# Last expert layer of a six-layer fp32 model: routing and scatter of rows in two halves of four tiles

### What does this kernel compute?

```python
def _L1_ffn_ref(hidden_states, ...):
    ...
    ln2 = _layernorm(hidden_after_attn, ln2_weight, ln2_bias).reshape(-1, H_)
    T = ln2.shape[0]
    logits = ln2 @ router_weight.T
    probs = jax.nn.softmax(logits, axis=-1)
    top_p, top_i = jax.lax.top_k(probs, TOP_K)
    cap = int(np.ceil(T * TOP_K / E * CAP_FACTOR))
    exp_idx = top_i.reshape(-1)
    gate = top_p.reshape(-1).astype(dtype)
    tok = jnp.repeat(jnp.arange(T), TOP_K)
    onehot = jax.nn.one_hot(exp_idx, E, dtype=jnp.int32)
    pos = (jnp.cumsum(onehot, axis=0) * onehot).sum(-1) - 1
    keep = pos < cap
    pos_c = jnp.where(keep, pos, cap)
    buf = jnp.zeros((E, cap + 1, H_), dtype)
    buf = buf.at[exp_idx, pos_c].add(ln2[tok] * keep[:, None].astype(dtype))
    h1 = jax.nn.gelu(jnp.einsum('ech,efh->ecf', buf, moe_w1))
    h2 = jnp.einsum('ecf,ehf->ech', h1, moe_w2)
    out_ent = h2[exp_idx, pos_c] * (gate * keep.astype(dtype))[:, None]
    moe_out = jnp.zeros((T, H_), dtype).at[tok].add(out_ent)
    return hidden_after_attn + moe_out.reshape(S_, B_, H_)
```

### What does the change do?

Choices, counts, ranks, slots and scatters are done for tiles 0 to 3 first and then for tiles 4 to 7. The logits' semaphore is now raised twice, after the logits of tile 3 and after those of tile 7, and the routing of the first half waits for the first. Each operation of VectorE, ScalarE and TensorE in the routing is issued twice, over 64 instead of 128 elements per partition (and over 4 instead of 8 where it has one for each tile). On VectorE all of the first half stands ahead of all of the second. On TensorE the ranks of both halves stand behind the logits of all tiles, and on ScalarE both halves' exponentials stand behind the normalisation and transposes of all tiles. The number of scatters stays 16, each of 128 rows; the experts' loop is the same.

```diff
@@ -2135,7 +2135,7 @@
             moments_ready, hN_ready = shared_as("moments_ready", 2 * TILES), shared_as("hN_ready", TILES)
             third_rstd = shared_as("rstd_ready", TILES)
             third_ready, sT_done, sT_ready = (signal(f"moe_{n}", TILES) for n in ("normed", "sT_done", "sT_ready"))
-            logits_done = signal("moe_logits_done", 1)
+            logits_done = signal("moe_logits_done", 2)
             nT_done, hT_ready = shared_as("nT_done", PAIRS), shared_as("hT_ready", PAIRS)
             q_done, k_done, v_done = shared_as("q_done", PAIRS), shared_as("qk_done", PAIRS), shared_as("v_done", TILES)
             qm_ready, kT_ready = shared_as("qbd_ready", PAIRS), shared_as("kT_ready", PAIRS)
@@ -2334,7 +2334,9 @@
                     output(c)
                 for c in range(TILES):
                     third_transposes(c)
-                    if c > 0:
+                    if c == TILES // 2:
+                        logits(c - 1).then_inc(logits_done, 1)
+                    elif c > 0:
                         logits(c - 1)
                     if c + AHEAD < TILES:
                         output(c + AHEAD)
@@ -2481,14 +2483,15 @@
                     chain.link(eng.bn_stats(stats[:, c], tokA[:, c]))
                     eng.bn_aggr(moments[:, c], stats[:, c]).then_inc(moments_ready, 1)
 
-            def routed(eng):
-                eng.wait_ge(logits_done, since(logits_done) + 1)
+            def routed(eng, halves):
+                eng.wait_ge(logits_done, since(logits_done) + halves)
 
             return (dict(sp=sp, pool_early=pool_early, pool=pool, pe=pe, act=act, dve_early=dve_early, dve=dve),
                     (normed, bank[:, 0:TILES, 0:E], routed))
 
         def experts_top2(L, tok, made, ln2, up_free, down_free):
             normed, logits, routed = made
+            HALVES = [slice(0, TILES // 2), slice(TILES // 2, TILES)]
 
 
 
@@ -2535,7 +2538,7 @@
             shifted_ready = sem(f"{L}_shifted_ready")
             exp_done = sem(f"{L}_exp_done")
             chosen_ready = sem(f"{L}_chosen_ready")
-            ranks_done = signal("moe_ranks_done", 1)
+            ranks_done = signal("moe_ranks_done", 2)
             slot_ready = sem(f"{L}_slot_ready")
             scattered = signal("moe_scattered", 16 * 2 * TILES)
             in_loaded = signal("moe_in_loaded", 16 * E)
@@ -2585,16 +2588,18 @@
                     load(e)
 
             def pool(eng):
-                routed(eng)
+                routed(eng, 1)
                 for t in counted:
                     eng.memset(t[:, 0:4], 0.0).then_inc(tables_ready, 1)
                 eng.wait_ge(zeroed, 80)
-                for i in range(2):
-                    eng.wait_ge(slot_ready, i + 1)
-                    for c in range(TILES):
-                        eng.indirect_dma_start(scr_in, bass.IndirectOffsetOnAxis(ap=slot_to[i][:, c:c + 1], axis=0),
-                                               normed[:, c], None, bounds_check=ROWS_E - 1,
-                                               oob_is_err=False).then_inc(scattered, 16)
+                for half in range(2):
+                    for i in range(2):
+                        eng.wait_ge(slot_ready, 2 * half + i + 1)
+                        for c in range(TILES)[HALVES[half]]:
+                            eng.indirect_dma_start(scr_in,
+                                                   bass.IndirectOffsetOnAxis(ap=slot_to[i][:, c:c + 1], axis=0),
+                                                   normed[:, c], None, bounds_check=ROWS_E - 1,
+                                                   oob_is_err=False).then_inc(scattered, 16)
 
                 eng.wait_ge(out_filled, 16)
                 for n in range(E):
@@ -2607,11 +2612,14 @@
                                                oob_is_err=False, compute_op=ALU.add).then_inc(out_added, 16)
 
             def pe(eng):
-                eng.wait_ge(chosen_ready, 1)
-                own, before_own = (t.rearrange("p c e -> p (c e)") for t in (chosen, counted[3][:, 3:3 + TILES]))
-                ranks = bank[:, 1, 0:TILES * E]
-                eng.matmul(ranks, const("before"), own, start=True, stop=False)
-                eng.matmul(ranks, const("ones"), before_own, start=False, stop=True).then_inc(ranks_done, 1)
+                for half in range(2):
+                    eng.wait_ge(chosen_ready, half + 1)
+                    lo = HALVES[half].start
+                    own, before_own = (t.rearrange("p c e -> p (c e)")
+                                       for t in (chosen[:, HALVES[half]], counted[3][:, 3 + lo:3 + lo + TILES // 2]))
+                    ranks = bank[:, 1, 0:TILES // 2 * E]
+                    eng.matmul(ranks, const("before"), own, start=True, stop=False)
+                    eng.matmul(ranks, const("ones"), before_own, start=False, stop=True).then_inc(ranks_done, 1)
 
                 def transpose_in(e, first=False):
                     eng.wait_ge(in_loaded, since(in_loaded) + 16 * e + 16)
@@ -2666,10 +2674,12 @@
                     transpose_out(e)
 
             def act(eng):
-                eng.wait_ge(shifted_ready, 1)
-                eng.activation(probs, probs_kept, ACT.Exp).then_inc(exp_done, 1)
-                eng.wait_ge(top_ready, 1)
-                eng.activation(top[:], best[:], ACT.Exp).then_inc(exp_done, 1)
+                for half in range(2):
+                    own = HALVES[half]
+                    eng.wait_ge(shifted_ready, half + 1)
+                    eng.activation(probs[:, own], probs_kept[:, own], ACT.Exp).then_inc(exp_done, 1)
+                    eng.wait_ge(top_ready, half + 1)
+                    eng.activation(top[:, own], best[:, own], ACT.Exp).then_inc(exp_done, 1)
 
                 def gelu(e, first=False):
                     for i in range(2):
@@ -2688,53 +2698,68 @@
                 setup_ready(eng, L)
 
                 def over_experts(v):
-                    return v.unsqueeze(2).broadcast_to([P, TILES, E])
+                    return v.unsqueeze(2).broadcast_to([P, TILES // 2, E])
 
                 def over_tiles(v):
-                    return v.unsqueeze(1).broadcast_to([P, TILES, E])
+                    return v.unsqueeze(1).broadcast_to([P, TILES // 2, E])
+
+                def choose(half):
+                    own = HALVES[half]
+                    routed(eng, half + 1)
+                    left, kept, top_at, higher = scratch[:, own], probs_kept[:, own], best[:, own], raised[:, own]
+                    chain.link(eng.tensor_reduce(top_at, logits[:, own], AX.X, ALU.max))
+                    eng.tensor_tensor(kept, logits[:, own], over_experts(top_at), ALU.subtract) \
+                       .then_inc(shifted_ready, 1)
+                    eng.wait_ge(shifted_ready, half + 1)
+                    chain.link(eng.tensor_scalar(left, kept, 0.0, None, ALU.is_equal))
+                    for i in range(2):
+                        chain.link(eng.tensor_tensor(left, left, over_tiles(const("countdown")), ALU.mult))
+                        chosen_by = slot_f[i][:, own]
+                        chain.link(eng.tensor_reduce(chosen_by, left, AX.X, ALU.max))
+                        chain.link(eng.tensor_tensor(onehot[i][:, own], left, over_experts(chosen_by), ALU.is_equal))
+                        if i == 0:
+                            chain.link(eng.tensor_copy(normed[:, own, FIRST], chosen_by))
+                            chain.link(eng.scalar_tensor_tensor(higher, onehot[0][:, own], MASKED, kept, ALU.mult,
+                                                                ALU.add))
+                            eng.tensor_reduce(top_at, higher, AX.X, ALU.max).then_inc(top_ready, 1)
+                            eng.wait_ge(top_ready, half + 1)
+                            chain.link(eng.tensor_tensor(left, higher, over_experts(top_at), ALU.is_equal))
+                    if half == 0:
+                        eng.wait_ge(tables_ready, 4)
+                    chain.link(eng.tensor_tensor(chosen[:, own], onehot[0][:, own], onehot[1][:, own], ALU.add))
+                    lo, hi = 4 + own.start, 4 + own.stop
+                    for i in range(3):
+                        d = 1 << i
+                        t = eng.tensor_tensor(counted[i + 1][:, lo:hi], counted[i][:, lo:hi],
+                                              counted[i][:, lo - d:hi - d], ALU.add)
+                        if i < 2:
+                            chain.link(t)
+                    t.then_inc(chosen_ready, 1)
+
+                def slots(half):
+                    own = HALVES[half]
+                    eng.wait_ge(exp_done, 2 * half + 2)
+                    chain.link(eng.tensor_reduce(inverse[:, own], probs[:, own], AX.X, ALU.add))
+                    chain.link(eng.reciprocal(inverse[:, own], inverse[:, own]))
+                    eng.tensor_copy(normed[:, own, GATE], inverse[:, own])
```

(53 more changed lines are left out.)

### What does the profiler show before the change?

The page is one execution under the profiler, slowest core; times in us unless marked ns, Lnnn a source line. Parts: engine busy times, 40 slices in busy tenths (PEclk is TensorE's granted clock), DMA queues, the critical chain, the costliest instruction groups (busy, mean ns, idle before and its releaser), DMA issues.

```text
span 1173.8 us, 31359 instructions
## 1 busy us (share of the span) xinstructions
PE 1022.4 (87%) x12936; PEld 806.8 (69%) x12937; DVE 628.4 (54%) x1262; ACT 467.3 (40%) x1352; POOL 234.3 (20%) x522
## 2 busy tenths in 40 slices
PE   6999999979988789999699999998999958625994
PEld 5777777667767666666477777776878746524993
DVE  3777777635666613222277777773424345632441
ACT  3655565555655401111265565562332224420110
POOL 2211211221121120000142111110000020143553
PEclk9999999987988769999799999999999978766997
DMA  7111111199102211012521111105200044002221
GB/s 205 46 39 38 47 38 44 32 272 376 36 2 74 55 50 36 27 31 64 189 69 38 47 38 43 42 20 196 93 2 2 2 151 139 3 23 86 45 49 25
DMA packets 56467, 82.50 MB, mean 70 GB/s; under 512 B 9476, under 2 KB 38047, under 8 KB 56048
## 3 DMA queue, kind: packets, MB, share of 16 engines
q1 hardware_dynamic: 49760, 69.07, 19.4%
q0 software_dynamic: 6576, 11.54, 4.0%
HBM read 69.06 MB, written 13.44 MB: 70 GB/s over the span
## 4 chain that ended last, share of the span: by engine, by line
PE 70%; DVE 8%; issue 6%; DMA 5%; POOL 4%; ACT 4%; SPq 2%; POOLq 0%; DVEq 0%; ACTq 0%
PE bank L439 10%; PE bank L451 9%; PE bank L475 5%; PE bank L1898 5%; PE bank L1608 5%; PE bank L1626 4%; PE bank L465 3%; PE bank L527 3%; DMA out<-work,L1m_token 3%; PE bank L1903 2%; PE bank L1956 2%; POOL out L2605 2%; PE bank L1035 1%; PE bank L504 1%; PE bank L407 1%
## 5 line engine op out<-in xcount | busy, mean ns | idle before, releaser
L606 ACT ACTIVATE big<-bank,softmax_max 128x257 f32<-128x257 f32 x256 | 120.0, 482 | 111.2 <-DVE softmax_max L689 111.2
L439 PE MATMUL bank<-big,xw 128*128 128x256 f32 x512 | 140.7, 399 | 1.7 <-DMA big<-in_ctxT 1.7
L451 PE MATMUL bank<-xw,big 128*128 128x256 f32 x512 | 124.0, 385 | 0.0
L695 DVE COPY big<-bank 128x512 f32<-128x512 f32 x128 | 88.5, 691 | 51.8 <-PE bank L475 51.7
L439 PEld LDWEIGHTS bank<-big,xw 128*128 128x128 f32 x512 | 89.7, 194 | 33.1 <-issue 22.8
L451 PEld LDWEIGHTS bank<-xw,big 128*128 128x128 f32 x512 | 92.6, 190 | 14.2 <-issue 2.8
L336 POOL TENSOR_TENSOR big<-big,last_masks 128x8 f32<-128x8 f32 x64 | 15.8, 246 | 332.3 <-DVE big L721 332.3
L475 PE MATMUL bank<-consts,big 128*128 128x128 f32 x512 | 80.4, 280 | 1.8 <-DVE big L695 1.2
L721 DVE TENSOR_TENSOR big<-big,softmax_inverse 128x1028 f32<-128x1028 f32 x64 | 78.6, 1229 | 2.2
L689 DVE TENSOR_REDUCE softmax_max<-bank 128x4 f32<-128x1028 f32 x64 | 78.0, 1219 | 3.0 <-PE bank L465 3.0
L475 PEld LDWEIGHTS bank<-consts,big 128*128 128x128 f32 x512 | 58.5, 140 | 28.7 <-DVE big L695 20.7
(11 more groups left out here) (333 smaller groups left out, 1953.2 us busy)
## 6 DMA issues: line engine op xcount, KB each, us to landing
big<-in_ctxT SPq DMA_DIRECT2D x64, 257.0 KB, 2.8
big<-in_L_ffn_w SPq DMA_DIRECT2D x16, 1024.0 KB, 19.0
big<-in_L_ffn_w1T SPq DMA_DIRECT2D x8, 1024.0 KB, 13.6
big<-in_L_ffn_w2T SPq DMA_DIRECT2D x8, 1024.0 KB, 12.0
work<-row_slots SPq DMA_DIRECT2D x16, 162.5 KB, 2.4
row_slots<-zeros POOLq DMA_DIRECT2D x2, 1280.0 KB, 18.9
big<-in_L_attn_Wkv SPq DMA_DIRECT2D x1, 2048.0 KB, 11.5
scratch_in<-zeros POOLq DMA_DIRECT2D x2, 960.0 KB, 8.7
```

The costliest lines, as they stand in the source:

```text
L439: t = eng.matmul(bank_k[:, m], wk[:, k, m * P:(m + 1) * P], ctxT[b % 2][:, k, 0:2 * P], start=k == 0, stop=k == DK - 1)
L451: t = eng.matmul(bank_v[:, c], ctxT[b % 2][:, k, c * P:(c + 1) * P], wv[:, k], start=k == 0, stop=k == DK - 1)
L606: t = eng.activation(probs[b % 2][:, r], bank_s[:, r], ACT.Exp, bias=neg_max[:, b % 2, r:r + 1], accum_out=row_sum[:, b % 2, r:r + 1])
L695: eng.tensor_copy(probsT[:, c], bank_pT).then_inc(pT_ready, 1)
```

### What were the times without the change?

| | |
|---|---|
| median of 3 runs | 1174.83 us (1172.72 to 1183.89) |
| profiled execution | 1175.52 us, span 1173.8 us |
| mean granted TensorE clock of the span | 0.923 |
| busy share of the span | PE 87%, PEld 69%, DVE 54%, ACT 40%, POOL 20% |
| the chain that ended last, by engine | PE 70%, DVE 8%, issue 6%, DMA 5%, POOL 4%, ACT 4%, SPq 2% |

### Faster or slower?

Change in run time: -0.65%.

| | before | after |
|---|---|---|
| median of 20 runs | 1176.34 us (1172.4 to 1184.23) | 1169.44 us (1166.25 to 1173.56) |
| profiled execution, its span | 1175.52 us, 1173.8 us | 1169.61 us, 1167.9 us |
| mean granted TensorE clock | 0.923 | 0.926 |

The ratio is 0.9935, with a 95% interval of 0.9921 to 0.995: the kernel became faster by 0.5 to 0.8%. The two medians lie 6.9 us apart, the ratio of 0.9935 stands for 7.6 us. The lines of the kernel after have moved: L2698 is now L2758, L2613 is L2621, L2595 is L2599 and L2577 is L2580.

What follows compares the result with a forecast made beforehand. GpSimd's issue of 16 scatters (20.3 us) was taken as the longest part, so the gain is its earlier start: 5.1 us overlap plus 0.9 and 0.6 from halved operations, first scatter 6.5 us earlier; 1174.8 - 6.4 = 1168.4 us, range 1166 to 1172.

Steps and rivals of the forecast that it cites:

- What bounds the stage: Between last logits and experts' loop: GpSimd's issue of 16 scatters, 20.3 us, is longest and stays; only its start moves.
- The overlap with the last logits: VectorE's routing of the first half starts at about 1030.6, behind its own last reduction, 5.1 us earlier.
- The halved operations: Routing operations over 64 elements take 0.23 us instead of 0.29, saving 0.9 us up to the ranks and 0.6 behind.
- TensorE and ScalarE in their program order: Ranks behind the last logits (1035.6) and ScalarE free at 1034.4, choices ready at 1035.4: neither costs more than some tenths.
- The second half hidden: VectorE has the second half's slots at about 1045.5, while GpSimd's first eight scatters last until 1049.1.
- The way to the other side: VectorE's work slows GpSimd's scatters to 1.7 us and delays the second half: gain gone, about 1175.5 us; no separate chance.
- shift as a block: Everything behind the last scatter (about 1058.2), TensorE's cold start included, moves earlier together; the loop stays paced by GpSimd's adds.

### Why was the prediction right?

The forecast was 1168.4 us, in 1166 to 1172; the kernel took 1169.44 us. It was reached from 1174.8 us, the median of three runs of the kernel before, less 6.4 us; over 20 runs that kernel took 1176.34 us, and the medians lie 6.9 us apart. So the sum started 1.5 us low and took off 0.5 us too little, and part of its closeness is luck; what was forecast well is the gain. The main cause is that GpSimd's first scatter starts 6.58 us earlier, at 1038.80 instead of 1045.38 us, in front of 16 scatters that take 1.28 us each before and after.

- **What bounds the stage.** The forecast said that the issue of the 16 scatters stays and only their start moves. From first to last scatter it was 19.36 us before and 19.39 after. With the first half routed as early as in the changed kernel, but the scatters held back until all slots were there, the kernel took 1.0012 of the time before (0.9991 to 1.0033): the whole gain was gone. So the start of the scatters carries the gain, and not the early routing as such.
- **The overlap with the last logits, 5.1 us.** VectorE was forecast to start at 1030.6 and started at 1030.40, against 1035.73 before, because what held it was the wait of 5.18 us for the logits of the last tile. With only that wait put back, the first scatter came 8.3 us behind the last logits, in both profiles of that kernel, instead of 3.24: 5.07 us of the 6.53 us that this stretch became shorter. In time the same kernel was 1.3 us over the changed one in one set of runs and 6.7 us in the other, so the size of this term rests on the stretch and not on the times.
- **The halved operations, 1.5 us.** The forecast interpolated 0.23 us for 64 elements between rows of 0.29 and 0.18 us; the rows after show 0.22 to 0.23. With the wait put back and nothing else, the stretch was 8.3 us against 9.77 us before: 1.46 us, where 1.5 us was forecast (0.9 up to the ranks, 0.6 behind them).
- **TensorE and ScalarE in their program order.** The ranks stand behind the last logits on TensorE. The forecast had the choices ready at 1035.4, just before TensorE is free at 1035.6. They were ready at 1035.12, the ranks started at 1035.40, and VectorE waited 0.80 us for them against 0.60 before. The order cost some tenths, as forecast.
- **The second half hidden.** Forecast at 1045.5, the last slots came at 1045.74, well before the ninth scatter at 1049.22. With neither half's chain hidden, the first scatter came 16.17 us behind the last logits and the kernel took 1.0034 of the time before (1.001 to 1.0059).
- **The way to the other side.** The forecast's case against itself was that VectorE's work beside the scatters slows GpSimd: at 1.7 us from one scatter to the next, instead of 1.28, the gain would be gone and the time 1175.5 us. Its own numbers give 1175.1 (16 times 0.42 us on 1168.4), and VectorE was at work beside the first six scatters only, so that by an estimate (6 times 0.42 us) about 2.5 us could have been lost in this way. Those that ran beside it took 0.97 to 0.99 us (1.15 the first, as before), those after it 0.97 to 0.98. The Trainium skill, page "SBUF — State Buffer", section "SBUF: two separate sides", says that GpSimd can't write the descriptors of its DMAs while VectorE runs a two-port performance mode. No such slowing shows here, with VectorE at fp32 operations of 64 elements, most of them with two inputs or a reduction. Whether any of them ran in such a mode the traces do not tell, so this is no test of that rule.

**The step that was off, though the sum held:** the forecast let everything behind the scatters, the cold start of TensorE included, shift as a block. From the last scatter (1064.74 before, 1058.19 after) to the first add it took 18.49 us after, against 17.45 before. The first up projection on TensorE and the first add, before:

```profile
1071.25 4.15 PE L2632 MATMUL bank<-work,big 128*128 128x160 f32 x16 [0.89 <-DVE work L2744]
1082.19 1.50 POOL L2605 DMA_INDIRECT out<-work,L1m_token  x1 [16.47 <-DVE work L2768]
```

and after:

```profile
1064.69 4.63 PE L2640 MATMUL bank<-work,big 128*128 128x160 f32 x16 [0.89 <-DVE work L2769]
1076.68 1.50 POOL L2610 DMA_INDIRECT out<-work,L1m_token  x1 [17.52 <-DVE work L2793]
```

The windows of the loop's start show the granted clock as the number ahead of the last two. Before:

```profile
1073.00:1074.00 1.00, 1.00 (x5) 1.00 (x5) 0.91 (x1) 0.21 (x1) 0.00 (x0) 0.50 0.38 124
1074.00:1075.00 1.00, 1.00 (x7) 1.00 (x6) 0.00 (x0) 0.22 (x1) 0.00 (x0) 0.62 0.10 35
1075.00:1076.00 1.00, 1.00 (x11) 1.00 (x11) 0.22 (x1) 0.44 (x1) 0.00 (x0) 1.00 1.03 350
```

and after:

```profile
1067.50:1068.50 1.00, 1.00 (x5) 1.00 (x5) 0.00 (x0) 0.16 (x1) 0.00 (x0) 0.50 0.17 57
1068.50:1069.50 1.00, 1.00 (x7) 0.96 (x6) 0.00 (x0) 0.14 (x1) 0.00 (x0) 0.50 1.05 349
1069.50:1070.50 1.00, 1.00 (x7) 1.00 (x6) 0.54 (x2) 0.29 (x1) 0.00 (x0) 0.57 1.04 346
```

The granted clock was 0.5, which is 1.2 GHz, until about 1074.8 before and 1070.4 after, worked out from the means 0.62 and 0.57; the projection took 4.15 and 4.63 us. The difference comes and goes with the execution. Over the profiles of kernels with this same loop it took 4.15, 4.24 and 4.32 us in three and 4.63 to 4.64 us in four, and the stretch from the last scatter to the first add was 17.4 to 17.5 us in the three with the shorter one, two of them variants of the new program, and 18.2 to 18.5 in the four others; the variant that waits for all logits had 18.18 us in one profile and 17.44 in the other. The Trainium skill, page "TensorE: Matmul & The Clock Gate", section "What's actually happening", calls the number of matmuls that run cold variable from run to run of one kernel; these profiles agree. With TensorE kept at work until the loop by extra matmuls, its first projection took 2.44 us, but it then waited 1.48 us for the rows of the second expert, and the ratio stayed at 0.9935 (0.991 to 0.996). That wait belongs to this one profile: the load of those rows was issued 0.34 us later than in the changed kernel and took 3.3 us to land, against 2.2 to 2.5 us in the seven others. What the cold start costs when the load lands in its usual time is therefore open. Behind the first add the loop is no fixed block either: from the first to the last add it took 83.49 us before and 83.09 after, but 85.66 in the second profile of the very same changed kernel.

**What stays open.** The ratio 0.9935 is 7.6 us of 1176.34 (the medians differ by 6.9), the scatters' start explains 6.5, and the profiled spans differ by 5.9. The interval, 5.9 to 9.3 us, holds the 6.5. But with the wait for the last logits put back the kernel took 0.9955 and 0.9969 of the time before where 0.999 was worked out, the first of them outside its interval, though its stretches around the routing were as worked out. In that profile 6.4 us had been won between 212 and 380 us, in stages that the change does not touch, at a granted clock of 0.87 against 0.82. Seven profiles of the new program and its variants had the last logits' end anywhere from 1028.81 to 1036.63 us; of the program before there is one, 1035.61. The three early ones end the logits at 1028.81 to 1032.32 us; in each the shift against the kernel before arises between 240 and 400 us, and the mean granted clock of 0 to 1025 us is 0.95 in them and 0.94 in the other four and in the kernel before. Those four end the logits within 1.1 us of the kernel before, so the new program is not always faster upstream. Whether it is on average a microsecond or two faster there, or these were lucky executions, the runs do not settle.

### What carries over to other kernels?

Where a serial chain of small operations ends in a long string of equal issues on another engine, only the time of the first issue counts, and splitting the chain pays as long as the second part's results arrive before the string has used up the first's. Look for the first part's data and for the engine's own earliest free moment: the later of the two sets how much a split can win. Here it was the engine, whose last work ahead of the routing ended 5.2 us before the last logits, while the logits of tile 3 had ended about 0.8 us before that. Price the change by the stretch between two marks around it, because the rest of a long kernel may vary by as much as the gain.

### What did the runs show of the hardware that was not expected?

Operations of VectorE over 64 and 128 fp32 elements in each partition took 0.22 and 0.29 us, so two half operations cost 1.5 times one whole one: from the last logits to the first scatter the two half chains in a row took 16.17 us, against 9.77 for one whole chain. The stages before the change, the same work in every run, differed by 7.8 us between profiles (last logits at 1028.81 to 1036.63 us), with the granted clock of 240 to 440 us between 0.82 and 0.87; three profiles at 0.85 in that window ended the logits at 1032.32, 1035.56 and 1036.63 us, so this window's mean alone does not order them. TensorE's granted clock, still 1.00 while the engine stood from 1057.0 to 1060.4, averaged 0.61 over the 3.0 us of extra matmuls behind that pause.
